# ACT instead of SyncE issues the load of the residual and the store of the result, at new places in the order

## The chip, the cores and the metric

The kernel runs on the 8 cores of one Trainium2 chip, each with one eighth of the batch. Each core has the engines TensorE (PE in the profile, its weight loads PEld), VectorE (DVE), ScalarE (ACT), GpSimd (POOL) and SyncE (SP), which here only issues DMAs. The metric is the device time of the slowest core in microseconds (us); the kernel before took 238.08 us, the median of 3 runs.

## The reference

Cross-attention with four separate groups of keys. All eight cores together have 64 elements of 256 rows and 320 columns; the context has 120 rows per element.

```python
residual = hidden_states                                  # 64 x 256 x 320
q = _heads(hidden_states @ to_q_w)                        # 20 heads of 16
h_txt = _sdpa(q, _heads(ehs_txt @ to_k_w), _heads(ehs_txt @ to_v_w))   # 77 keys
h_obj = _sdpa(...)                                        # 4 keys, own weights
h_oth = _sdpa(...)                                        # 4 keys, own weights
h_ip  = _sdpa(...)                                        # 35 keys, own weights
out = _merge(h_txt) + _merge(h_obj) + _merge(h_oth) + _merge(h_ip)
out = out @ to_out_w + to_out_b
out = (out + residual) / 1.0
```

Each `_sdpa` has its own softmax. The last line is what the change touches: the residual is the input `x` itself, and `out` is the result.

## The kernel before, in words

A core does 8 elements, numbered 0 to 7 (`b` in the code). The first part of the span prepares weights, keys and values of all elements. Then each element goes through stages: projection of the queries; copies of the queries in three bf16 parts into one stacked tile (`q_stack`, six DMAs of 192 KB, L502) and of the keys (`k_stack`, L490); scores on TensorE and their maxima on DVE; the maxima, turned, into the stack too (L512); scores again with the maxima taken off, and exponentials on ACT (L846); sums, their inverses, stacked by DMA (L520); normalising on DVE (L1011, a tile of TensorE times the exponentials); values times weights on TensorE (L683), in three pieces that ACT copies out (`copy_attention`, L892 and L893: `att_hi`, `t_raw`); and the projection of the output in two halves of 128 rows (L698 to L701).

At the end of an element stand four steps round the tile `xres`, which has two buffers used in turn (`HB` is 2, so element b uses the buffer of element b - 2):

- `load_residual`, L536: 320 KB of `x` into `xres`. From element 2 on it waits for `stored`, that is, until the result of element b - 2 has landed in memory.
- `add_bias` on POOL, L1133: adds the bias to the whole tile, after the load has landed.
- `finish` on DVE, L1013: adds one half of the projected output, after `biased`; the second half completes `out_done` for the element.
- `store_result`, L542: waits for both halves (`out_done`) and writes 320 KB of `xres` out.

The order of work on each engine is written out by tables of numbers. Each table gives, for each element, a planned point in time for a step; `at(OUTPUTS, 4)` is the planned point of the element's output projection plus 4. Each engine's program runs through the points from `BEGIN` to `END` and issues at each what is due; at one point, the order of the list `steps` decides. The numbers only set an order: an engine takes its instructions strictly one after another, and an instruction that waits for a semaphore holds up all behind it on that engine. A DMA is issued by the engine in whose order it stands, and takes its place in that engine's own DMA queue.

Of the kernel before, what the change touches and what calls it, by code (L numbers as in the profile page):

```python
# [98 lines left out]
OUTPUTS = (1246, 1510, 1635, 1809, 2002, 2116, 2323, 2681)  # L99
RESIDUALS = (594, 1035, 1453, 1605, 1726, 1903, 2047, 2156)  # L100


def at(origin, *steps):

    return tuple(tuple(t + step for t in origin) for step in steps)
# [38 lines left out]
BIAS_AT = at(OUTPUTS, -58)  # L144
O_AT = at(OUTPUTS, 0, 51)
FINISH = at(OUTPUTS, 35, 85)
OUT_STORE = at(OUTPUTS, 4)
RES_LOAD = at(RESIDUALS, 0)

WO_LOAD = -2857  # L150
SPLIT_AT = (315, 350)
# [39 lines left out]
def cross_attention(nc, source, out):  # L191
# [5 lines left out]
    with ctx:  # L197
# [19 lines left out]
        R, HB, PB = 3, 2, 3  # L217
# [219 lines left out]
        def _(sp):  # L437
# [95 lines left out]
                load_raw(WO)  # L533
                sp.dma_start(bias_sb[:, :], source["bias"]).then_inc(bias_in, 16)

            def load_residual(b, _):  # L536
                i = b % HB
                if b >= HB:
                    sp.wait_ge(stored[i], 16 * (b // HB))
                sp.dma_start(xres[:, i, :, :], source["x"][b:b + 1, :, :].rearrange("o (p h) c -> (o p) h c", h=2)).then_inc(xres_in[i], 16)  # L540

            def store_result(b, _):  # L542
                i = b % HB
                sp.wait_ge(out_done, 2 * b + 2)
                sp.dma_start(out[b:b + 1, :, :].rearrange("o (p h) c -> (o p) h c", h=2), xres[:, i, :, :]).then_inc(stored[i], 16)

            def iteration(now):
                steps = [
                    (X_LOAD, next_x),
                    (INV_STACK, stack_inverses),  # L550
                    (Q_LOAD, next_queries),
                    (K_LOAD, next_keys),
                    (V_LOAD, load_values),
                    (M_LOAD, stack_maxima),
                    (RES_LOAD, load_residual),
                    (OUT_STORE, store_result),
                ]
                for times, step in steps:
                    for b, x in due(times, now):
                        step(b, x)  # L560
                if now == WO_LOAD:
                    load_output_weights()
# [237 lines left out]
        def _(act):  # L800
# [84 lines left out]
            def copy_attention(b, c):  # L885
# [6 lines left out]
                nc.scalar.activation(att_hi[:, i, c, :], t_ps[:, 0:S], ACT.Copy)  # L892
                nc.scalar.activation(t_raw[:, :], t_ps[:, 0:S], ACT.Copy).then_inc(t_copied, 1)  # L893

            def iteration(now):
                steps = [
                    (EXPS, exponentials),
# [7 lines left out]
                    (MAX_HIGH, high_max),  # L905
                    (DEN_COPY, copy_den),
                    (MAX_MID, mid_max),
                ]
                for times, step in steps:
                    for b, x in due(times, now):  # L910
# [370 lines left out]
```

## Time and profile before

| what | value |
|---|---|
| median of 3 runs (lowest to highest) | 238.08 us (236.91 to 238.18) |
| the profiled execution's own time | 237.62 us |
| span of its slowest core (core 2) | 235.3 us |
| spans of the eight cores | 226.2 to 235.3 us |
| mean granted TensorE clock, core 2 | 0.949 of full speed |
| busy share PE, DVE, ACT, POOL | 83%, 61%, 53%, 49% |
| bytes moved by DMA, core 2 | 37.29 MB |

The profile is of one execution, on the slowest of its cores; the span runs from the first to the last instruction, and the rest of the execution's time lies around it. Busy shares are means over stages with different limits. ACTq and SPq are the queues in which ACT and SyncE issue DMAs; issuing is not counted as busy time of the engine.

### The profile page before, as it was taken

The page shows a single profiled execution, that of the slowest core. Times are in us where ns is not written, and L with a number is a line of the kernel's source. Part 1 is how long each engine was busy: PE and PEld are TensorE (multiplying, and loading weights), DVE is VectorE, ACT ScalarE, POOL GpSimd, SP SyncE. Part 2 cuts the span into 40 slices and gives each one's busy share as a digit, 9 for nine tenths or more (in the row PEclk, how much of TensorE's full clock was granted, in tenths as well). Part 3 has the DMA queues.
Part 4 walks back from the last instruction along what each step waited for, and adds up shares of the span by engine and source line. Part 5 has one row for each costly group of instructions (what it writes and reads, how often), then busy time and mean ns, then how long its engine had stood idle before and what let it go on. Part 6 is the DMA issues. An engine that isn't in the chain of part 4 may idle for free.

```text
span 235.3 us, 5065 instructions; the slowest of 8 cores (226.2 to 235.3 us)
## 1 busy us (share of the span) xinstructions
PE 195.2 (83%) x1887; PEld 153.0 (65%) x1887; DVE 144.2 (61%) x258; ACT 125.6 (53%) x287; POOL 114.6 (49%) x167
## 2 busy tenths in 40 slices
PE   0087898999719878789799999999999989999994
PEld 0076877988508556476597587877577756757553
DVE  1254333358534636544959797987998867778832
ACT  2347455315412777756846688686935856631230
POOL 0006663244621745647545878656633470747442
PEclk9999589999986999979859999999999999999999
DMA  5999944799992573964953934935734032312322
GB/s 120 242 304 307 259 139 133 203 302 256 208 218 73 148 183 88 223 185 116 230 135 101 264 114 114 224 108 152 197 107 128 22 106 85 114 58 92 111 59 111
DMA packets 33584, 37.29 MB, mean 159 GB/s; under 512 B 4124, under 2 KB 30452, under 8 KB 33560
## 3 DMA queue, kind: packets, MB, share of 16 engines
q1 hardware_dynamic: 32175, 35.56, 57.6%
q10 hardware_dynamic: 1385, 1.41, 1.9%
q8 instruction: 15, 0.25, 0.5%
q14 instruction: 9, 0.07, 0.1%
HBM read 16.49 MB, written 3.85 MB: 86 GB/s over the span
## 4 chain that ended last, share of the span: by engine, by line
PE 44%; DMA 23%; SPq 16%; DVE 6%; ACT 5%; issue 4%; POOL 0%; ACTq 0%
DMA q_stack<-q_part 12%; SPq L502 7%; PE t_ps L683 6%; DMA x_sb<-in_x_t 6%; PE r_ps L662 5%; SPq L490 5%; PE a_ps L623 5%; DMA txt_land<-in_ctx_txt 4%; PE b_ps L650 4%; PE t_ps L670 4%; PE q_ps L698 3%; PE q_ps L600 3%; PE a_ps L730 3%; PE q_ps L701 2%; DVE p_sb L1011 2%
## 5 line engine op out<-in xcount | busy, mean ns | idle before, releaser
L997 DVE TENSOR_REDUCE m_sb<-a_ps 128x8 f32<-128x616 f32 x80 | 46.2, 619 | 31.2 <-PE a_ps L623 31.1
L1011 DVE TENSOR_TENSOR p_sb<-r_ps,p_sb 120x512 f32<-120x512 f32 x80 | 51.8, 679 | 8.4 <-PE r_ps L662 8.0
L846 ACT ACTIVATE p_sb<-b_ps 120x512 f32<-120x512 f32 x80 | 45.7, 596 | 10.2 <-PE b_ps L650 9.9
L623 PE MATMUL a_ps<-k_stack,q_stack 96*128 96x120 bf16 x320 | 25.7, 228 | 10.1 <-DMA q_stack<-q_part 6.9
L650 PE MATMUL b_ps<-q_stack,k_stack 108*120 108x256 bf16 x160 | 29.9, 286 | 2.7 <-ACT p_sb L846 2.1
L662 PE MATMUL r_ps<-inv_stack,bcast_sb 96*120 96x256 bf16 x160 | 30.5, 286 | 1.9 <-DVE p_sb L1011 1.8
L1087 POOL TENSOR_TENSOR q_rest<-q_rest,q_part 128x256 f32<-128x256 f32 x24 | 16.9, 705 | 29.6 <-ACT q_rest L822 29.5
L623 PEld LDWEIGHTS a_ps<-k_stack,q_stack 96*128 96x128 bf16 x320 | 19.5, 103 | 17.6 <-DMA q_stack<-q_part 8.4
L1158 POOL TENSOR_TENSOR att_lo<-t_raw,att_hi 128x256 fp32r<-128x256 f32 x24 | 17.6, 733 | 20.3 <-ACT t_raw L893 20.1
L662 PEld LDWEIGHTS r_ps<-inv_stack,bcast_sb 96*120 96x120 bf16 x160 | 18.0, 136 | 9.2 <-DVE p_sb L1011 6.3
L600 PE MATMUL q_ps<-x_hi,wq_hi 128*128 128x256 f32 x66 | 21.2, 345 | 2.8 <-DVE wq_lo L1041 2.0
L650 PEld LDWEIGHTS b_ps<-q_stack,k_stack 108*120 108x120 bf16 x160 | 18.1, 138 | 7.3 <-ACT p_sb L846 5.9
L683 PE MATMUL t_ps<-p_sb,v_sb 120*32 120x256 f32 x320 | 22.2, 386 | 0.5 <-ACT t_raw L893 0.5
L1181 POOL TENSOR_TENSOR k_blk<-rest,k_blk 128x308 bf16<-128x308 f32 (+2 forms) x10 | 8.3, 832 | 26.2 <-ACT k_blk L944 26.2
L892 ACT ACTIVATE att_hi<-t_ps 128x256 fp32r<-128x256 f32 x24 | 9.2, 384 | 21.5 <-PE t_ps L683 17.7
L670 PE MATMUL t_ps<-p_sb,den_sb 120*32 120x256 f32 x320 | 18.9, 381 | 0.3 <-ACT t_raw L893 0.3
L821 ACT ACTIVATE q_part<-q_ps 128x256 bf16<-128x256 f32 x22 | 8.5, 386 | 18.9 <-PE q_ps L604 18.8
L1091 POOL TENSOR_TENSOR q_part<-q_rest,q_part 128x256 bf16<-128x256 f32 x24 | 16.6, 711 | 3.6 <-ACT q_part L830 3.6
L600 PEld LDWEIGHTS q_ps<-x_hi,wq_hi 128*128 128x128 f32 x66 | 14.6, 221 | 4.1 <-DVE wq_lo L1041 2.2
L1006 DVE RECIPROCAL inv<-den 128x256 f32<-128x256 f32 x8 | 14.0, 1744 | 1.5 <-ACT den L871 1.5
L698 PE MATMUL q_ps<-wo_lo,att_hi 128*128 128x320 f32 x42 | 14.1, 337 | 0.4 <-ACT m_t L863 0.3
L670 PEld LDWEIGHTS t_ps<-p_sb,den_sb 120*32 120x32 f32 x320 | 9.8, 109 | 6.7 <-issue 1.0
(134 smaller groups left out, 387.9 us busy)
## 6 DMA issues: line engine op xcount, KB each, us to landing
q_stack<-q_part SPq DMA_DIRECT2D x48, 192.0 KB, 3.5
k_stack<-k_blk SPq DMA_DIRECT2D x46, 90.0 KB, 2.2
x_sb<-in_x_t SPq DMA_DIRECT2D x8, 384.0 KB, 7.3
xres<-in_x SPq DMA_DIRECT2D x8, 320.0 KB, 3.0
out<-xres SPq DMA_DIRECT2D x8, 320.0 KB, 2.5
inv_stack<-inv_part SPq DMA_DIRECT2D x24, 64.0 KB, 2.2
txt_land<-in_ctx_txt SPq DMA_DIRECT2D x2, 616.0 KB, 11.4
q_stack<-m_t SPq DMA_DIRECT2D x24, 48.0 KB
```

Of the source, the lines that this page charges most:

```text
L600: nc.tensor.matmul(q, wq_hi[:, k, col], x_hi[:, k, :], start=(k == 0), stop=False)
L623: last = nc.tensor.matmul(a_ps[:, bank, j * NKEY:(j + 1) * NKEY], q_stack[0:NROW, i, at, half * P:(half + 1) * P], k_stack[0:NROW, i, at, ...
L650: last = nc.tensor.matmul(score_bank(n)[:, h, :], k_stack[:, i, at, :], q_stack[:, i, at, :], start=True, stop=True)
L662: last = nc.tensor.matmul(r[:, h, :], bcast_sb[:, 4 * (g // 4) + j, :], inv_stack[:, i, g % 4, :], start=True, stop=True)
L670: last = nc.tensor.matmul(t_ps[32 * j:32 * j + 32, 0:S], den_sb[:, g, :], p_sb[:, b % PB, n, :], start=(g == 0), stop=(g == G - 1), tile_p ...
L683: last = nc.tensor.matmul(t_ps[32 * j:32 * j + 32, 0:S], v_sb[:, i, n, :], p_sb[:, b % PB, n, :], start=(g % 2 == 0), stop=(g % 2 == 1 or ...
L698: nc.tensor.matmul(o[:, 0:C], att_hi[:, i, k, rows], wo_lo[:, k, :], start=(k == 0), stop=False)
L846: nc.scalar.activation(p_sb[:, b % PB, 2 * u:2 * u + 2, :], score_bank(PAIRS * b + u), ACT.Exp, scale=SCALE).then_inc(exp_done, 1)
L997: nc.vector.tensor_reduce(dst(first, first + 1), src[:, :, :, at:at + n], AX.X, ALU.max)
L1011: nc.vector.tensor_tensor(both, norm_bank(PAIRS * b + u), both, ALU.mult).then_inc(p_done, 1)
L1087: nc.gpsimd.tensor_tensor(q_rest[:, c, :], q_rest[:, c, :], q_part[:, 0, c, :], ALU.subtract).then_inc(q_left, 1)
L1158: nc.gpsimd.tensor_tensor(att_lo[:, i, c, :], t_raw[:, :], att_hi[:, i, c, :], ALU.subtract).then_inc(t_low, 1)
```

## The change

`load_residual` and `store_result` move, unchanged in what they wait for and signal, from SyncE's program into ACT's. Their planned points change too: the store from 4 to 115 after the point of the output projection, the load from a table of its own (`RESIDUALS`) to 170 ahead of that point. At one point of time both stand behind all other steps of ACT.

```diff
-OUT_STORE = at(OUTPUTS, 4)
-RES_LOAD = at(RESIDUALS, 0)
+OUT_STORE = at(OUTPUTS, 115)
+RES_LOAD = at(OUTPUTS, -170)
...
-            def load_residual(b, _):
-                i = b % HB
-                if b >= HB:
-                    sp.wait_ge(stored[i], 16 * (b // HB))
-                sp.dma_start(xres[:, i, :, :], source["x"][b:b + 1, :, :].rearrange("o (p h) c -> (o p) h c", h=2)).then_inc(xres_in[i], 16)
-
-            def store_result(b, _):
-                i = b % HB
-                sp.wait_ge(out_done, 2 * b + 2)
-                sp.dma_start(out[b:b + 1, :, :].rearrange("o (p h) c -> (o p) h c", h=2), xres[:, i, :, :]).then_inc(stored[i], 16)
...
-                    (RES_LOAD, load_residual),
-                    (OUT_STORE, store_result),
...
+            def load_residual(b, _):
+                i = b % HB
+                if b >= HB:
+                    act.wait_ge(stored[i], 16 * (b // HB))
+                act.dma_start(xres[:, i, :, :], source["x"][b:b + 1, :, :].rearrange("o (p h) c -> (o p) h c", h=2)).then_inc(xres_in[i], 16)
+
+            def store_result(b, _):
+                i = b % HB
+                act.wait_ge(out_done, 2 * b + 2)
+                act.dma_start(out[b:b + 1, :, :].rearrange("o (p h) c -> (o p) h c", h=2), xres[:, i, :, :]).then_inc(stored[i], 16)
...
+                    (RES_LOAD, load_residual),
+                    (OUT_STORE, store_result),
```

The orders of TensorE, DVE and POOL are the same before and after. On SyncE the sixteen instructions are gone and the rest keep their order. Three places show what happens on ACT. In the rows of the change, ACT's line numbers are 13 lower than before (`copy_attention` is L879 and L880, the new load L886, the new store L891).

First place: the load of element 0. Before, on SyncE, it stands behind the six query copies of element 3 (the fourth set):

```order
L490 DMA k_stack<-k_blk 16x8x360 x6
L502 DMA q_stack<-q_part 16x8x768 x6
L540 DMA xres<-in_x 128x640
L441 DMA x_sb<-in_x_t 128x768
L530 DMA v_land<-v_rows 77x320
```

In the change it stands on ACT between two copies of query parts (L817), which belong to element 5, whose query copies SyncE issues at that time:

```order
L833 ACTIVATE p_sb<-b_ps 120x512 [waits v_done,b_done]
L796 ACTIVATE x_hi<-x_sb 128x768 [waits x_in0,q_done]
L817 ACTIVATE q_part<-q_rest 128x256 [waits q_left]
L886 DMA xres<-in_x 128x640
L817 ACTIVATE q_part<-q_rest 128x256 [waits q_left]
```

So the load has moved to a later place, and into another queue.

Second place: the end of the program, elements 4 to 7. Before, on SyncE, the loads of elements 6 and 7 (L540) stand between stores (L545), and the last two stores follow each other:

```order
L520 DMA inv_stack<-inv_part 32x4x256 [waits i_hi,r_done]
L520 DMA inv_stack<-inv_part 32x4x256 [waits i_mid]
L520 DMA inv_stack<-inv_part 32x4x256 [waits i_lo]
L545 DMA out<-xres 128x640 [waits out_done]
L540 DMA xres<-in_x 128x640 [waits stored0]
L545 DMA out<-xres 128x640 [waits out_done]
L540 DMA xres<-in_x 128x640 [waits stored1]
L545 DMA out<-xres 128x640 [waits out_done] x2
```

In the change, on ACT, behind the last copies of elements 6 and 7 (`xres<-in_x` is the load of element 7, the `out<-xres` rows are the stores of elements 5, 6 and 7):

```order
L891 DMA out<-xres 128x640 [waits out_done]
L879 ACTIVATE att_hi<-t_ps 128x256 [waits t_low,o_done,v_done]
L880 ACTIVATE t_raw<-t_ps 128x256
L879 ACTIVATE att_hi<-t_ps 128x256 [waits t_low,v_done]
L880 ACTIVATE t_raw<-t_ps 128x256
L879 ACTIVATE att_hi<-t_ps 128x256 [waits t_low,v_done]
L880 ACTIVATE t_raw<-t_ps 128x256
L891 DMA out<-xres 128x640 [waits out_done]
L886 DMA xres<-in_x 128x640 [waits stored1]
L891 DMA out<-xres 128x640 [waits out_done]
```

The load of element 7 has moved from ahead of the store of element 6 to behind it.

Third place: the store of element 3 and the load of element 5. Before, on ACT, the copy of the sums (`den`) follows directly on a piece of the attention:

```order
L892 ACTIVATE att_hi<-t_ps 128x256 [waits t_low,o_done,v_done]
L893 ACTIVATE t_raw<-t_ps 128x256
L871 ACTIVATE den<-t_ps 128x256 [waits recip_done,d_done]
L892 ACTIVATE att_hi<-t_ps 128x256 [waits t_low,v_done]
L893 ACTIVATE t_raw<-t_ps 128x256
```

In the change both DMAs stand between them, the load with a wait for the landing of the store ahead of it (`stored1`):

```order
L879 ACTIVATE att_hi<-t_ps 128x256 [waits t_low,o_done,v_done]
L880 ACTIVATE t_raw<-t_ps 128x256
L891 DMA out<-xres 128x640 [waits out_done]
L886 DMA xres<-in_x 128x640 [waits stored1]
L858 ACTIVATE den<-t_ps 128x256 [waits recip_done,d_done]
L879 ACTIVATE att_hi<-t_ps 128x256 [waits t_low,v_done]
L880 ACTIVATE t_raw<-t_ps 128x256
```

The store of element 4 and the load of element 6 stand one behind the other in the same way, further on (between the first and the second piece of element 6). The store of element 1 and the load of element 3 have three activations between them.

## Rows read from the trace of the kernel before

**Rows 1.** The chain that ended last: shares by engine, then by line.

```profile
PE 44%; DMA 23%; SPq 16%; DVE 6%; ACT 5%; issue 4%; POOL 0%; ACTq 0%
DMA q_stack<-q_part 12%; SPq L502 7%; PE t_ps L683 6%; DMA x_sb<-in_x_t 6%; PE r_ps L662 5%; SPq L490 5%; PE a_ps L623 5%; DMA txt_land<-in_ctx_txt 4%; PE b_ps L650 4%; PE t_ps L670 4%; PE q_ps L698 3%; PE q_ps L600 3%; PE a_ps L730 3%; PE q_ps L701 2%; DVE p_sb L1011 2%
```

**Rows 2.** Waits of SyncE's queue: for whom, us in total, times, longest.

```profile
SPq L545 <- DVE xres L1018: 15.8, 5, 6.8
...
SPq L540 <- DMA out<-xres: 7.9, 5, 2.9
```

**Rows 3.** Timeline of SyncE's queue: start, us, instruction (load of element 2).

```profile
173.23 0.59 SPq L540 DMA_DIRECT2D xres<-in_x  x1
```

**Rows 4.** Timeline of ACT, with a DMA issue of its own (ACTq).

```profile
83.39 0.60 ACT L846 ACTIVATE p_sb<-b_ps 120x512 f32<-120x512 f32 x1 [0.16 <-PE b_ps L650]
83.61 0.32 ACTq L927 DMA_DIRECT2D v_rows<-v_raw  x1
83.88 0.59 ACT L846 ACTIVATE p_sb<-b_ps 120x512 f32<-120x512 f32 x1
```

**Rows 5.** Timeline of DVE, 219 to 236 us: the last halves of `finish` (L1018).

```profile
220.02 0.49 DVE L1018 TENSOR_TENSOR xres<-q_ps,xres 128x320 f32<-128x320 f32 x1 [0.49 <-PE q_ps L701]
...
229.39 0.49 DVE L1018 TENSOR_TENSOR xres<-q_ps,xres 128x320 f32<-128x320 f32 x1 [1.60 <-PE q_ps L701]
230.99 0.49 DVE L1018 TENSOR_TENSOR xres<-a_ps,xres 128x320 f32<-128x320 f32 x1 [1.11 <-POOL xres L1137]
232.09 0.49 DVE L1018 TENSOR_TENSOR xres<-a_ps,xres 128x320 f32<-128x320 f32 x1 [0.61 <-PE a_ps L701]
```

**Rows 6.** Timeline of ACT, the activations beside the new places.

```profile
180.65 0.38 ACT L871 ACTIVATE den<-t_ps 128x256 f32<-128x256 f32 x1 [1.72 <-PE t_ps L670]
...
183.06 0.39 ACT L892 ACTIVATE att_hi<-t_ps 128x256 fp32r<-128x256 f32 x1 [0.22 <-PE t_ps L683]
...
204.19 0.38 ACT L893 ACTIVATE t_raw<-t_ps 128x256 f32<-128x256 f32 x1
207.13 0.38 ACT L871 ACTIVATE den<-t_ps 128x256 f32<-128x256 f32 x1 [2.57 <-PE t_ps L670]
...
215.41 0.38 ACT L893 ACTIVATE t_raw<-t_ps 128x256 f32<-128x256 f32 x1
218.51 0.38 ACT L892 ACTIVATE att_hi<-t_ps 128x256 fp32r<-128x256 f32 x1 [2.72 <-PE t_ps L683]
...
221.12 0.38 ACT L893 ACTIVATE t_raw<-t_ps 128x256 f32<-128x256 f32 x1
```

**Rows 7.** DMA issues by line: queue, count, size, median us to landing.

```profile
out<-xres SPq DMA_DIRECT2D x8, 320.0 KB, 2.5
...
v_rows<-v_raw ACTq DMA_DIRECT2D x6, 160.0 KB, 6.8
```

**Rows 8.** The tile `xres`: landing of its sixteen transfers.

```profile
DMA to landing us min/median/max: 2.2/3.0/4.4
```

**Rows 9.** The chain in order of time, at the last query copy of element 5.

```profile
130.90 5.10 DMA q_stack<-q_part
```

**Rows 10.** Timeline of TensorE: what waits for these copies (idle in brackets).

```profile
136.05 0.59 PE L623 MATMUL a_ps<-k_stack,q_stack 96*128 96x120 bf16 x8 [0.27 <-DMA q_stack<-q_part]
```

**Rows 11.** Stretches of 1 us: busy by engine, granted TensorE clock, DMA share, GB/s.

```profile
113.00:114.00 1.00, 0.00 (x0) 0.00 (x0) 1.00 (x4) 0.66 (x2) 0.22 (x1) 1.00 1.02 275
...
117.00:118.00 1.00, 0.82 (x5) 0.42 (x4) 0.84 (x2) 0.98 (x2) 0.92 (x2) 0.50 0.97 220
...
130.00:131.00 1.00, 1.00 (x19) 0.74 (x12) 0.11 (x1) 0.38 (x1) 1.00 (x2) 1.00 1.05 278
```

**Rows 12.** Timeline of SyncE's queue: last load, last two stores.

```profile
222.73 0.33 SPq L540 DMA_DIRECT2D xres<-in_x  x1
229.91 3.04 SPq L545 DMA_DIRECT2D out<-xres  x2
```

**Rows 13.** Timeline of POOL: the bias of element 7.

```profile
229.33 1.56 POOL L1137 TENSOR_TENSOR xres<-xres,bias_sb 128x640 f32<-128x640 f32 x1
```

## The prediction

> **What bounds the kernel now.** The profiled execution took 237.62 us, of which 235.3 are the span of its slowest core, so 2.3 lie around it. The median of the three runs shown is 238.08, or 0.46 more; all sums below are made against 237.62. I read the chain that ended last first, by engine and by line [rows 1]. TensorE holds 44% of it, transfers 23%, SyncE's queue 16%, ACT's queue nothing. So SyncE's issue time is a real part of the path, and sixteen instructions taken out of that queue could be worth something. The same rows say which of its instructions are on the path: L502 and L490, the stacking of queries and keys. Neither L540 (load of the residual) nor L545 (store of the result) is among the lines named. Next comes SyncE's own waiting [rows 2]: it stood 15.8 us for `out_done` ahead of a store and 7.9 us for a landed store ahead of a load. Large sums, but a wait counts only where something held up behind it is late for the path, and neither line is in the chain. Last I read the end of the kernel, element 7, row by row, since there nothing follows that could absorb a delay.
>
> **What goes from SyncE.** Sixteen issues; one took 0.59 us [rows 3]. All of them at this price and on the path would be 16 x 0.59 = 9.4 us. I take 0, because none is in the chain, and keep one issue (0.6 us, for instance the one of [rows 3], which stands right ahead of a copy of the inverses) as the bound on the side of a gain.
>
> **What ACT pays for issuing.** ACT already issues a few DMAs. One of 0.32 us stands between two exponentials [rows 4]; the second exponential starts 0.49 us after the first, before the first's 0.60 us are over. So the issue lies beside the running activation and costs nothing. I take 0 for all sixteen as such; where ACT stands idle and there is no cover, one costs its 0.32, and this is counted below where it matters.
>
> **Stores that wait on ACT.** A store now stands in ACT's order and waits there for both halves of `finish` on DVE. For elements 0 to 5 that is long done or just done: the tightest I find is element 5, whose second half starts at 220.02 and ends at 220.51 [rows 5], while ACT comes to the store after the activation that starts at 221.12 [rows 6]. So six stores wait for nothing.
>
> **Loads that wait on ACT.** From element 2 on a load waits for the landing of the store two elements back, and everything behind it on ACT waits too. In three places store and load stand close together in ACT's new order. (a) Store 1 follows the copy that starts at 180.65 and load 3 stands ahead of the one at 183.06 [rows 6]. A store lands in 2.5 us [rows 7]: 180.65 + 2.5 + 0.32 for issuing the load = 183.47, so what follows is 0.41 late. (b) Store 3 and load 5 stand together between 204.19 and 207.13: 204.19 + 2.82 = 207.01, just in time. (c) Store 4 and load 6 between 215.41 and 218.51: 218.23, in time. Behind (a) stand `att_hi`, an exponential and the middle part of the maxima; TensorE is nearly always busy there, so I count it almost whole. Together 0.4. With a faster landing (2.2, the shortest of the sixteen transfers, [rows 8]) it is 0.1 or nothing; with the median of all sixteen, 3.0, it is 0.91 + 0.38 + 0.22 = 1.5. I stay near the lower end because the row for stores says 2.5.
>
> **Loads beside the query copies.** Load 0 was issued by SyncE in its own queue, behind a set of query copies. Now ACT issues it at about 129 us, in a second queue, while six copies of 192 KB are under way. The last of those takes 5.10 us to land and is in the chain [rows 9], and TensorE stands 0.27 us for it at 136.05 [rows 10]. The DMA engines are full there: share 1.05 at 278 GB/s [rows 11]. 320 KB at that rate are 1.2 us. If the copies go first, the load costs 0; if it is served wholly ahead of their end, 1.2. I take 0.5, below the middle, because part of the 1.2 can be served after the last copy. Load 2 does the same at about 168 us, but when most of its batch has gone: 0.2, bounds 0 and 1.2. Loads 1 and 3 to 7 fall between the sets of copies, where I count 0.
>
> **The tail, which decides.** In SyncE's order the load of element 7 came ahead of the store of element 6, and was issued at 222.73 [rows 12], 6.6 us before the bias that needs it was started. In ACT's order it comes behind that store (the second place of the order rows). Store 6 waits for the second half of `finish` of element 6, which starts at 229.39 and ends at 229.88 [rows 5]; SyncE issued it at 229.91 [rows 12]. So load 7 can't be issued before 229.91 + 0.33 for issuing the store + 0.05 between the two = 230.29. What hung on it: the bias on POOL, 1.56 us, which came behind other work of POOL's and started at 229.33 [rows 13] and ended at 230.89, and then two halves of `finish` at 230.99 and 232.09, the last ending at 232.58 [rows 5]. Now: 230.29, and 3.0 for landing (the median of the sixteen, [rows 8]) = 233.29; 0.1 until POOL starts, as DVE needed behind the bias; 1.56 of bias = 234.95; 0.1 and two halves of 0.49 back to back = 236.03. That is 3.45 us behind 232.58, and what follows (store, its landing, the end) is the same. I take 3.4. With the shortest landing, 2.2, it is 2.6; with the longest, 4.4, it is 4.8. TensorE's last work, which that second half at 232.09 followed at once, is then out of the path. Since the wait is on the element's own data, every core pays it, so it doesn't matter which core is the slowest.
>
> Sum: 237.62 + 3.4 (tail) + 0.5 + 0.2 (loads beside copies) + 0.4 (ACT waits) - 0 = 242.1.
>
> **The rivals.** First, the tail alone: what I count upstream is hidden or given back, 237.62 + 3.4 = 241.0. For it speaks that the upstream terms are small against idle time on ACT and DVE; against it that TensorE has little idle time behind 136 us.
>
> Second, full sharing: DMA engines serve two queues in turn, and the loads push the copies back by their whole time. 237.62 + 3.4 + 1.2 + 1.2 + 0.4 = 243.8. For it speaks that transfers of 160 KB on ACT's queue took 6.8 us to land in the busy first part [rows 7], far above the 3.0 that is the median of transfers of 320 KB later [rows 8]: the queues do share. It could cost more: TensorE stood idle from 113 to 114, and at 117 to 118 its granted clock was 0.50, half of full speed (1.2 of 2.4 GHz) [rows 11]; an idle time of 0.27 + 1.2 at 135 us is of that size. The Trainium skill (DMA: Bandwidth & Descriptors, section "Queues, rings and completion order") says that each DMA engine goes round-robin between the queues it has work for, packet by packet. By that rule the sum is this rival's. The trace agrees as far as the slow landings go; no run here shows the copies themselves beside a load on ACT's queue.
>
> Third, the other sign: SyncE's queue was the bound more than the chain shows, and its copies start earlier by what is taken out ahead of them. To end faster than before this must pay back 3.4 and the 1.1 upstream and then some: eight of the sixteen issues at 0.59 is the point from which it decides, and with ten it gives 237.62 + 3.4 - 5.9 = 235.1. Against it: no xres instruction in the chain, and SyncE itself waits 23.7 us for others in these two lines [rows 2]. The Trainium skill (same page, section "Issuing engines are not separate DMA queues") says that issuing from several engines saves only the sequencer's time; that is all this rival has to live on.
>
> Fourth, no change to speak of, about 238.5: the change doesn't move the path, because the load of element 7 lands quickly and SyncE's relief pays the rest. It needs a landing near 2.2 and three issues on the path.
>
> **How the numbers follow.** A measurement of this kernel can tell about 0.5%, or 1.2 us, from no change, so "same" reaches from 236.9 to 239.3. Chances: my forecast 46%, the tail alone 25%, full sharing 17%, no change 7%, SyncE's relief 5%. Slower: 46 + 25 + 17 = 88%; same 7%; faster 5%. The time I give is the forecast's, 242.1. The range: its low end is the tail alone with a landing 1.0 below my value (or one issue gained and a little less), 240.0; its high end is full sharing with 0.6 for the clock, 244.4. This leaves out the last two rivals and the far ends.
>
> **What will show it.** Right: on ACT's queue the load of element 7 right behind the store of element 6 near the end, POOL waiting for it for 3 us or more, both halves of the last `finish` back to back, and the end of the span 3.4 us further behind the last activation than before, on every core. The chain of waits then ends in DMA, POOL, DVE. Upstream: TensorE's idle time for the query copies near 136 us (0.27 before) grows by 0.5; ACT waits for a landed store ahead of load 3. Wrong: if POOL's last wait is under 2 us, the tail is mis-sized; if TensorE's last matmul comes earlier than 232 us, SyncE's relief is real; if it comes later than 234, the loads cost more upstream than I count, by sharing or through the clock.

## The result, and the profile after

The changed kernel took 244.01 us, the kernel before 237.50 beside it (medians of four runs each). The ratio leaves out one run of 255.35 us, in which cores 0 to 3 had a granted clock of 0.82 to 0.88, and is 1.0307 with an interval of 1.0254 to 1.036: about 7.3 us (0.0307 x 237.5). The forecast had 4.5 for the tail and the upstream terms together (242.1 against 237.62). The sign and the largest term were right; what lies upstream of the tail was far too small.

The page of the changed kernel shows nearly the same split by engine as [rows 1], and ACT's queue holds almost nothing of the chain:

```profile
PE 42%; DMA 24%; SPq 16%; issue 6%; ACT 5%; DVE 5%; POOL 1%; POOLq 1%; ACTq 0%; DVEq 0%
```

**The tail.** The rows that answer to [rows 5], on core 5, the slowest: the last `finish` of element 6 and the two halves of element 7 in DVE's timeline.

```profile
231.67 0.49 DVE L1018 TENSOR_TENSOR xres<-q_ps,xres 128x320 f32<-128x320 f32 x1 [1.60 <-PE q_ps L688]
237.38 0.89 DVE L1018 TENSOR_TENSOR xres<-a_ps,xres 128x320 f32<-128x320 f32 x2 [5.21 <-POOL xres L1137]
```

To [rows 13] answers the last bias in POOL's timeline:

```profile
235.74 1.53 POOL L1137 TENSOR_TENSOR xres<-xres,bias_sb 128x640 f32<-128x640 f32 x1 [4.10 <-DMA xres<-in_x]
```

And to [rows 12] the end of ACT's queue, with store 6, load 7 and store 7:

```profile
232.19 0.35 ACTq L891 DMA_DIRECT2D out<-xres  x1
232.58 0.44 ACTq L886 DMA_DIRECT2D xres<-in_x  x1
238.30 0.34 ACTq L891 DMA_DIRECT2D out<-xres  x1
```

Element 6 is finished at 231.67 + 0.49 = 232.16, the store goes out at once, load 7 behind it at 232.58, POOL stands 4.10 us for its landing, and the last finish ends at 237.38 + 0.89 = 238.27. From one end to the other that is 6.11 us; before it was 232.58 - 229.88 = 2.70 [rows 5]. So the tail costs 3.41 us, on the forecast's 3.4. On the other seven cores the stretch is 6.12 to 6.31 us.

**Upstream, at load 0.** ACT's timeline on core 5, where ACT issues load 0 (L886):

```profile
125.53 0.60 ACT L833 ACTIVATE p_sb<-b_ps 120x512 f32<-120x512 f32 x1
125.55 2.41 ACTq L886 DMA_DIRECT2D xres<-in_x  x1
126.01 0.85 ACT L796 ACTIVATE x_hi<-x_sb 128x768 fp32r<-128x768 f32 x1
126.74 0.43 ACT L817 ACTIVATE q_part<-q_rest 128x256 bf16<-128x256 f32 x1
128.01 0.42 ACT L817 ACTIVATE q_part<-q_rest 128x256 bf16<-128x256 f32 x1 [0.84 <-issue]
```

SyncE's queue at that time, with the copies of keys and of queries of element 5:

```profile
120.08 3.74 SPq L490 DMA_DIRECT2D k_stack<-k_blk  x6
125.72 4.55 SPq L502 DMA_DIRECT2D q_stack<-q_part  x6
```

The issue takes 2.41 us, not the 0.32 of [rows 4]; it is 1.97 to 2.52 on the eight cores. It begins with SyncE's six query copies, ends at 127.96, when three of them are out, and only then can ACT write the last part of the query (L817 at 128.01, 0.84 us idle before). SyncE's last three copies wait for that part: its six take 4.55 us, where they took 3.71 to 4.04 before. On TensorE the idle time in the row of [rows 10] has grown from 0.27, the most on any core before, to 1.14 us:

```profile
134.97 0.59 PE L610 MATMUL a_ps<-k_stack,q_stack 96*128 96x120 bf16 x8 [1.14 <-DMA q_stack<-q_part]
```

On seven of eight cores it is 0.60 to 1.85 us.

**Upstream, at load 1.** This one I had counted at nothing. ACT issues it at once (0.34 us), while SyncE's three copies of the maxima (L512) go out; TensorE needs these for the scores of `b_ps`. ACT's queue, core 5:

```profile
153.69 0.34 ACTq L886 DMA_DIRECT2D xres<-in_x  x1
```

SyncE's queue:

```profile
153.54 3.01 SPq L512 DMA_DIRECT2D q_stack<-m_t  x3
```

TensorE, which stands still for 2.13 us ahead of those scores:

```profile
160.82 0.40 PE L637 MATMUL b_ps<-q_stack,k_stack 108*120 108x256 bf16 x2 [2.13 <-issue]
```

"issue" here means that the row before it names no releaser. The program's wait there is for the landing of the L512 copies, so I read it as that; the experiments below bear it out. Six of eight cores have such idle time (0.59 to 2.13 us), none has it in the trace before.

**The clock.** What follows that idle time on core 5, in stretches of 1 us (columns as in [rows 11]; the granted clock stands behind the five engines):

```profile
158.00:159.00 1.00, 0.69 (x11) 0.48 (x9) 0.69 (x2) 0.66 (x2) 0.00 (x0) 1.00 0.76 173
159.00:160.00 1.00, 0.00 (x0) 0.00 (x0) 1.00 (x3) 0.00 (x0) 0.97 (x2) 1.00 0.63 171
160.00:161.00 1.00, 0.18 (x2) 0.21 (x3) 0.01 (x1) 0.00 (x0) 0.38 (x1) 1.00 0.44 120
161.00:162.00 1.00, 1.00 (x10) 1.00 (x9) 0.52 (x1) 0.74 (x2) 0.00 (x0) 0.88 0.65 172
162.00:163.00 1.00, 1.00 (x7) 1.00 (x7) 0.77 (x2) 0.16 (x1) 0.00 (x0) 0.50 0.29 86
163.00:164.00 1.00, 1.00 (x9) 0.94 (x8) 0.00 (x0) 0.77 (x3) 0.04 (x1) 0.50 0.00 0
164.00:165.00 1.00, 1.00 (x13) 0.56 (x14) 0.55 (x1) 1.00 (x3) 1.00 (x2) 0.50 0.00 0
```

TensorE does nothing at 159 to 160 and little in the next; from 161.8 on it is granted 0.50 (1.2 of 2.4 GHz) for 3.4 us while it is busy throughout, which loses it 1.7 us of work. Core 5 so pays 2.13 + 1.7 here, though other work can make some of it good. Between 128 and 200 us the clock falls on none of the eight cores before, and on five of them after (0, 2, 3, 4 and 5; on cores 0 and 3 twice).

**A measure for upstream.** One stretch holds all of this and none of the tail: from SyncE's first `k_stack` copy of element 5 (120.08 above) to the end of element 6's finish (232.16). Its mean over the eight cores is 106.8 us before and 110.9 after, so 4.1 upstream and, by the same mean, 3.5 in the tail; together 7.6, against the 7.3 of the times. The mean of a single profile scatters: a kernel that is the same upstream as the one before (the first experiment) has 107.8, so upstream is 3 to 4.

### The profile page after: what moved, and what is told of

The parts are those of the page before. It is cut to its first block, busy times and chain, and to the rows that moved or that the text cites. A ratio compares the mean times of both kernels' runs of the same rounds, so it can differ in the third digit from the quotient of the medians.

```text
span 241.0 us, 5065 instructions; the slowest of 8 cores (228.1 to 241.0 us)
## 1 busy us (share of the span) xinstructions
PE 196.0 (81%) x1887; PEld 153.7 (64%) x1887; DVE 144.3 (60%) x258; ACT 125.7 (52%) x287; POOL 114.3 (47%) x167
## 4 chain that ended last, share of the span: by engine, by line
PE 42%; DMA 24%; SPq 16%; issue 6%; ACT 5%; DVE 5%; POOL 1%; POOLq 1%; ACTq 0%; DVEq 0%
DMA q_stack<-q_part 11%; PE t_ps L670 7%; DMA txt_land<-in_ctx_txt 6%; PE a_ps L610 6%; PE r_ps L649 6%; DMA x_sb<-in_x_t 5%; PE t_ps L657 5%; PE b_ps L637 5%; SPq L502 5%; SPq L490 4%; SPq L444 3%; PE q_ps L587 3%; PE q_ps L685 3%; PE q_ps L591 2%; PE q_ps L688 2%
## 5 line engine op out<-in xcount | busy, mean ns | idle before, releaser
L610 PEld LDWEIGHTS a_ps<-k_stack,q_stack 96*128 96x128 bf16 x320 | 20.0, 105 | 18.4 <-DMA q_stack<-q_part 8.9
L879 ACT ACTIVATE att_hi<-t_ps 128x256 fp32r<-128x256 f32 x24 | 9.2, 384 | 21.8 <-PE t_ps L670 18.0
L587 PEld LDWEIGHTS q_ps<-x_hi,wq_hi 128*128 128x128 f32 x66 | 14.1, 214 | 3.9 <-DVE wq_lo L1041 2.1
```

The lines of the kernel that those rows point to most:

```text
L587: nc.tensor.matmul(q, wq_hi[:, k, col], x_hi[:, k, :], start=(k == 0), stop=False)
L610: last = nc.tensor.matmul(a_ps[:, bank, j * NKEY:(j + 1) * NKEY], q_stack[0:NROW, i, at, half * P:(half + 1) * P], k_stack[0:NROW, i, at, ...
```

## The experiments

All are made by moving points in the two tables `OUT_STORE` and `RES_LOAD`; what is computed stays the same. "The stretch" is the measure just given, "falls" the number of cores on which the clock falls between 128 and 200 us.

| kernel | ratio to before, interval | stretch, us | falls |
|---|---|---|---|
| before | | 106.8 | 0 |
| after | 1.0307 [1.0254, 1.036] | 110.9 | 5 |
| e1_load7_late | 1.0191 [1.0104, 1.0278] | 107.8 | 0 |
| e2_load7_early | | 109.7 | 3 |
| e3_load0_quiet | 1.0296 [1.0176, 1.0416] | 108.5 | 3 |
| e4_all_mended | 1.0037 [0.9989, 1.0084] | 107.5 | 0 |
| g1_load0_back | 1.0107 [1.0071, 1.0142] | 107.7 | 0 |
| g2_load1_back | 1.0047 [0.9995, 1.0099] | 108.8 | 1 |
| g5_load2_back | 0.9995 [0.9949, 1.0041] | 107.9 | 3 |
| g3_store0_back | 0.9981 [0.9936, 1.0025] | 107.4 | 0 |
| g4_no_landing_waits | 1.0039 [0.9987, 1.0091] | 107.5 | 0 |
| h3_load7_back | 1.0105 [1.0042, 1.0167] | 107.4 | 0 |
| k2_behind_third | 1.0268 [1.0128, 1.0407] | 110.6 | 4 |
| k1_same_place | | 109.7 | 5 |
| h2_issue_probe | | 106.8 | 0 |
| m1_in_keys | | 107.2 | 0 |
| m2_between | | 107.7 | 0 |

The stretches of e2 and g2 are those of executions of 241.28 and 240.16 us, far above the shortest of the same kernels (235.95 and 236.03), so they count for less than the others. The last four kernels have one run each: 238.95, 234.92, 239.91 and 236.75 us, from the top. Single runs of the kernel before lie between 234 and 241, so these four are read by their rows.

### The tail by itself

e1_load7_late leaves everything on SyncE and only moves load 7 behind store 6; e2_load7_early is the changed kernel with load 7 alone moved ahead of store 6.

```diff
-RESIDUALS = (594, 1035, 1453, 1605, 1726, 1903, 2047, 2156)
+RESIDUALS = (594, 1035, 1453, 1605, 1726, 1903, 2047, 2511)
```

> The kernel before with one number changed: SyncE issues the load of element 7 behind the store of element 6, as ACT does in the change. Theory (the tail is 3.4 us of the loss, whoever issues it): 1.4% slower than before, about 241.4 against 238.0, with POOL waiting some 4 us for the last load on every core and the end of the last half of finish 6.1 us behind the end of element 6's (2.7 before). Rival (the late load costs only in company with what ACT's waits do): under 0.5%.

```diff
-RES_LOAD = at(OUTPUTS, -170)
+RES_LOAD = ((1076, 1340, 1465, 1639, 1832, 1946, 2153, 2260),)
```

> The change with one number changed: ACT issues the load of element 7 behind the first piece of element 7 and so ahead of the store of element 6. Theory: the tail's 3.4 us come back, ratio to the kernel before 1.0307 - 0.0143 = 1.016, about 241.8; the idle times of TensorE near 133 and 159 us and the falls of the granted clock behind them stay. Rival (all of the loss is the tail): ratio 1.00, about 238.

The first makes the kernel before slower by 1.9%. POOL's last bias there, core 1:

```profile
233.66 1.53 POOL L1137 TENSOR_TENSOR xres<-xres,bias_sb 128x640 f32<-128x640 f32 x1 [4.32 <-DMA xres<-in_x]
```

DVE's last halves on the same core:

```profile
229.35 0.49 DVE L1018 TENSOR_TENSOR xres<-q_ps,xres 128x320 f32<-128x320 f32 x1 [1.60 <-PE q_ps L701]
235.29 0.89 DVE L1018 TENSOR_TENSOR xres<-a_ps,xres 128x320 f32<-128x320 f32 x2 [5.44 <-POOL xres L1137]
```

So 6.34 us from end to end here (6.13 to 6.28 on the others), whichever engine issues. In the second kernel the same stretch is 2.71 (core 4, DVE), and POOL doesn't wait for the load:

```profile
233.60 0.49 DVE L1018 TENSOR_TENSOR xres<-q_ps,xres 128x320 f32<-128x320 f32 x1 [1.60 <-PE q_ps L688]
235.21 0.49 DVE L1018 TENSOR_TENSOR xres<-a_ps,xres 128x320 f32<-128x320 f32 x1 [1.11 <-POOL xres L1137]
236.31 0.49 DVE L1018 TENSOR_TENSOR xres<-a_ps,xres 128x320 f32<-128x320 f32 x1 [0.61 <-PE a_ps L688]
```

On all eight cores it is 2.70 to 2.71. Its four runs took 235.95, 241.28, 241.83 and 242.98 us, too far apart for a ratio: the first is the time of the kernel before (235.86 beside it), the others are 2.3 to 3.0% above that, so the times bear out neither the 1.016 expected nor the rival's 1.00. The rows show the upstream idle time still there without the tail: up to 1.40 us for the query copies of element 5 and up to 1.97 ahead of the scores.

### All at quiet places, and load 0 alone

```diff
-RES_LOAD = at(OUTPUTS, -170)
+RES_LOAD = ((1000, 1340, 1465, 1639, 1832, 1946, 2153, 2511),)
```

> The change with one number changed: ACT issues the load of element 0 some 5 us earlier, ahead of the query copies of element 5 instead of among them. Theory: issuing it takes 0.35 us in place of 2.0 to 2.5, TensorE's idle time ahead of the scores of element 5 near 133 us falls from 0.6-1.9 to 0.3 or less on every core, the fall of the granted clock behind it goes; 1 to 2 us less than the change, ratio to before 1.023 to 1.027. The idle time near 159 us stays. Rival A (the issue is slow because ACT's queue was idle for 30 us before): still 2 us and more. Rival B (falls of the clock are chance): no difference beyond noise, and falls at the old place.

```diff
-OUT_STORE = at(OUTPUTS, 115)
-RES_LOAD = at(OUTPUTS, -170)
+OUT_STORE = ((1400, 1625, 1750, 1924, 2117, 2231, 2438, 2796),)
+RES_LOAD = ((1000, 1180, 1530, 1639, 1832, 1946, 2153, 2260),)
```

> The change with all five places changed that the theory blames: loads of elements 0, 1 and 2 and the store of element 0 in stretches where the DMA engines are nearly empty, the load of element 7 ahead of the store of element 6. Theory (places cost, not the engine that issues): the time of before, 237 to 239, ratio 0.995 to 1.005; no idle time above 0.5 us near 133 or 159 us. Rival (ACT's issuing and waiting cost by themselves, with three loads still right behind a store): 240 or more, ratio above 1.008.

With all sixteen still on ACT but five of them at points between SyncE's sets of copies or, for load 7, ahead of store 6 (e4), the loss is gone: 1.0037, an interval that holds 1 and leaves room for 0.8% at most. So it is the places that cost, not the engine that issues. It isn't faster than before either: taking sixteen issues out of SyncE's order is worth nothing here that can be measured. In e3 load 0's issue is 0.38 us on all cores, and TensorE's idle time near 131 us is gone on seven of eight; that at the scores of element 5 (up to 1.02) and for the copies of element 7 (up to 2.55) stays, and the time hardly falls: 1.0296, where 1.023 to 1.027 was expected (the intervals overlap).

### One transfer back at a time

Each of these is e4 with one place of the change restored; the last but one instead moves loads 3, 5 and 6 behind the landing that they wait for. The line of e4 that is replaced is the last one above, so only the new line is shown.

```diff
+RES_LOAD = ((1076, 1180, 1530, 1639, 1832, 1946, 2153, 2260),)
```

> The mended version (the fourth kernel above) with one thing put back: the load of element 0 where the change has it, among the query copies of element 5. Theory: its issue takes 2.0 to 2.5 us on ACT on every core (0.37 in the mended version), TensorE stands 0.5 to 1.9 us for the query copies near 130 us on most cores (none in the mended version); 0.5 to 1.5 us more than the mended version, ratio to before 1.006 to 1.010. Rival (a slow issue is hidden by ACT's spare time): 2 us of issue, but no idle time on TensorE and no more time.

```diff
+RES_LOAD = ((1000, 1340, 1530, 1639, 1832, 1946, 2153, 2260),)
```

> The mended version with one thing put back: the load of element 1 where the change has it, beside the copies of the turned maxima of element 5. Theory (320 KB on ACT's queue hold up the three small copies, for which the scores of element 5 wait): TensorE idle 0.5 to 2 us ahead of those scores near 155 us on most cores; 0.5 to 1.5 us more. Rival (the store of element 0, issued 1.3 us later, is what holds them up): no idle time there, time of the mended version.

```diff
+RES_LOAD = ((1000, 1180, 1465, 1639, 1832, 1946, 2153, 2260),)
```

> The kernel with every transfer on ACT at a quiet place, with load 2 alone back at 1465, where the change has it. Theory (load 2 shares the DMA engines with the stacking copies of element 7): TensorE's idle time for those copies near 165 us is 0.5 to 2 us on most cores, and the time is 0 to 1 us above that of the kernel with quiet places (ratio to before 1.003 to 1.008). Rival (a load of a residual there is hidden, and the idle time near 165 us in the changed kernel came from load 0's and load 1's delays upstream): no such idle time above what the kernel before has on three cores (0.66 to 0.92 us), ratio 1.00 to 1.004.

```diff
+RES_LOAD = ((1000, 1180, 1530, 1639, 1832, 1946, 2153, 2511),)
```

> The kernel with every transfer on ACT at a quiet place, with load 7 alone back at 2511, behind store 6. Theory (the tail is a term by itself): POOL waits 4.0 to 4.3 us for the last load on all cores, the last finish ends 6.1 us behind element 6's, and the ratio to before is 1.014 to 1.019. Rival (the tail overlaps with delays upstream, so that the terms don't add): below 1.010.

```diff
+RES_LOAD = ((1000, 1180, 1530, 1650, 1832, 1980, 2170, 2260),)
```

> The mended version with the three loads that ACT has right behind a store (elements 3, 5, 6) placed later, so that the store has landed when ACT comes to them. Theory of the prediction (these waits cost 0.4 us): ACT no longer stands for a landed store; 0 to 0.4 us less than the mended version. Rival (SyncE's relief is worth something once nothing of this kind costs): faster than before, ratio under 0.995.

```diff
+OUT_STORE = ((1361, 1625, 1750, 1924, 2117, 2231, 2438, 2796),)
```

> The mended version with one thing put back: the store of element 0 where the change has it, 1.3 us behind the place of the load of element 1. Theory of the load: no idle time of TensorE ahead of the scores of element 5 near 155 us beyond 0.3, ratio as the mended version, 1.00. Rival (the store does it): idle 0.5 to 2 us there and 0.5 to 1.5 us more. If neither run shows the idle time, it takes both together.

Load 0 alone brings its long issue back on all cores (1.95 to 2.48 us), idle time for `q_stack` of 0.53 to 1.44 on seven of eight, and 1.0107. Load 1 alone (g2) brings idle time ahead of the scores on all eight cores, the largest on core 5, TensorE:

```profile
160.18 0.40 PE L637 MATMUL b_ps<-q_stack,k_stack 108*120 108x256 bf16 x2 [1.88 <-issue]
```

A fall of the clock follows there; the stretch grows by 1.3 over e4's, but it comes from the longest of the ten runs, and the ratio can't be told from e4's. Store 0 gives no such idle time, so it is load 1 that the copies of the maxima meet. Load 2 alone gives idle time of 0.56 to 1.39 for element 7's copies on five cores (before: 0.66 to 0.92 on three), and no time that can be told. The landing waits cost nothing that can be told, with intervals of half a per cent, 1.2 us, to either side.

The tail alone is 1.0105, less than the 1.014 expected, though its interval reaches from 1.0 us up to 4.0 (0.0042 and 0.0167 x 237.3); 3.4 us lies in it and in e1's. POOL waits 4.15 to 5.64 us, above the 4.0 to 4.3 expected on three cores, most on core 6, where the issue of load 7 alone took 1.59 us.

Loads 0 and 2 alone move the stretch by 0.2 and 0.4, within its scatter. With load 0 quiet and loads 1 and 2 in place (e3) it is 108.5, and with all three in place (after, e2) 110.9 and 109.7. By this measure load 0 is worth more in company than alone; by the times it is the other way round, 0.7% alone (1.0107 against e4's 1.0037) and 0.1% in company (1.0307 against e3's 1.0296), each uncertain by half a per cent or more. So whether the terms simply add isn't shown.

Falls of the clock come on no core with load 0 alone (g1), on one with load 1 alone (g2), on three with load 2 alone (g5), on five in k1, on three to five with two or three loads in the change's places (e3, e2, after).

### What load 0 does: the held issue, or the shared engines?

Five kernels, all e4 with other places for loads 0 to 2 (again the new line alone).

```diff
+RES_LOAD = ((1020, 1238, 1530, 1639, 1832, 1946, 2153, 2260),)
```

> The kernel with every transfer on ACT at a quiet place, but load 0 at 1020, while SyncE issues its six copies of k_stack for element 5, and load 1 at 1238, beside the first copies of q_stack for element 6. Theory (an issue on ACT takes long wherever SyncE issues a run of stacking copies back to back): load 1's issue takes 1.5 to 2.5 us, and load 0's 1.5 to 3.8. Rival (only the place of load 0 in the changed kernel, or only copies of q_stack, make the issue long): 0.3 to 0.4 us for one of the two or for both.

```diff
+RES_LOAD = ((1000, 1252, 1426, 1639, 1832, 1946, 2153, 2260),)
```

> The kernel with every transfer on ACT at a quiet place, but loads 1 and 2 at 1252 and 1426: between ACT's second and third low part of the query of elements 6 and 7, the place that load 0 has for element 5 in the changed kernel. Theory (an issue of ACT is held while SyncE issues the q_stack copies, which the second low part has just released): both issues take 1.5 to 2.5 us, the third low part comes late, and TensorE's idle time for q_stack near 150 and 165 us is 0.5 to 2 us. Rival (something about load 0 alone, as the state of its queue or of the chip at that time): 0.33 to 0.40 us for both.

```diff
+RES_LOAD = ((1080, 1256, 1430, 1639, 1832, 1946, 2153, 2260),)
```

> The kernel with every transfer on ACT at a quiet place, but loads 0, 1 and 2 directly behind ACT's third low part of the query of elements 5, 6 and 7, one or two instructions later than load 0 stands in the changed kernel. Theory (an issue of ACT is held for as long as SyncE issues q_stack copies): the issues still take 1.5 to 3 us, but no low part stands behind them, so SyncE's copies are not held up, TensorE's idle time for q_stack near 131 us is below 0.5 us on most cores, and the ratio to before is 1.00 to 1.006. Rival (the issue is long only at the start of the run of q_stack copies): 0.33 to 0.40 us here. Second rival (it is the shared DMA engines that make the stacking copies late, not ACT's order): idle time of 0.5 to 1.5 us for q_stack on most cores as behind the place of the changed kernel, ratio 1.007 to 1.014.

```diff
+RES_LOAD = ((1030, 1180, 1530, 1639, 1832, 1946, 2153, 2260),)
```

> The kernel with every transfer on ACT at a quiet place, but load 0 at 1030, in the middle of SyncE's six copies of k_stack for element 5, some 3.5 us ahead of its place in the changed kernel. Theory (the hold begins with the query copies of element 5): issue in 0.34 to 0.40 us. Rival (the hold lasts until a fixed event, SyncE's third copy of q_stack, wherever it starts): 4 to 6 us. The load then lands beside the query copies in part, so their time from issue to landing is between 3.5 us (alone) and 4.5 (beside a load).

```diff
+RES_LOAD = ((1060, 1180, 1530, 1639, 1832, 1946, 2153, 2260),)
```

> The kernel with every transfer on ACT at a quiet place, but load 0 at 1060, behind ACT's first low part of the query of element 5, between SyncE's copies of k_stack and those of q_stack. Theory (the hold begins with the query copies): 0.34 to 0.40 us, but query copies that land 4.0 to 4.7 us after their issue instead of 3.5, and TensorE idle for q_stack 0.5 to 1.5 us on most cores, since the load shares the DMA engines with them. Rival (fixed event): 2.5 to 3.5 us. Second rival (without a hold of ACT's low part there is no cost): copies in 3.5 us and no idle time above 0.5.

My theory of the held issue fell in part: h2's load 1 goes out in the middle of a run of `k_stack` copies in 0.34 to 0.36 us, and k1's loads 1 and 2 in 0.33 to 0.35. In k1 only load 2 met the query copies in time, 0.07 to 0.78 us behind the first of element 7; load 1 went out 0.9 to 2.5 us ahead of element 6's. m1 and m2, earlier in the same stretch as load 0, take 0.38. Of loads 0 to 2, only load 0 beside the query copies of element 5 has its issue held: 1.07 to 1.54 us in k2, 1.95 to 2.52 at the change's own place.

k2 shows that the copies are late without the held query part too. No query part stands behind load 0 there; both activations of L817 are through before its issue ends, and SyncE issues its six copies without a break (3.80 us). ACT, core 5:

```profile
122.50 1.21 ACTq L886 DMA_DIRECT2D xres<-in_x  x1
122.80 0.73 ACT L817 ACTIVATE q_part<-q_rest 128x256 bf16<-128x256 f32 x2
```

SyncE's queue, core 5:

```profile
121.93 3.80 SPq L502 DMA_DIRECT2D q_stack<-q_part  x6
```

TensorE waits for the copies all the same, 1.14 us here and 0.96 to 2.48 on seven cores, again near 167 us (1.13 to 2.55 on all eight), and the kernel loses 2.7% without any tail. That is above both ranges expected (at most 1.4% by sharing), and it isn't load 0's alone: all three loads stand beside query copies here, where the change has two. The reason stands in the rows of DMA issues of the stretch in which the six copies are issued (last column: median us from issue to landing). The kernel before, core 1:

```profile
q_stack<-q_part SPq DMA_DIRECT2D x6, 192.0 KB, 3.5
```

k2, core 5:

```profile
q_stack<-q_part SPq DMA_DIRECT2D x6, 192.0 KB, 5.1
xres<-in_x ACTq DMA_DIRECT2D x1, 320.0 KB, 5.5
```

The changed kernel, core 4:

```profile
q_stack<-q_part SPq DMA_DIRECT2D x6, 192.0 KB, 4.5
x_sb<-in_x_t SPq DMA_DIRECT2D x1, 384.0 KB, 6.4
xres<-in_x ACTq DMA_DIRECT2D x1, 320.0 KB, 6.3
```

In the median of the six, the copies for element 5 land 3.5 us after issue on every core before, 3.9 to 4.7 with load 0 back (g1), and 4.4 to 5.1 in k2. In the changed kernel it is 3.5 to 4.5; core 4, shown, is the highest. So the copies are served late beside a load on the other queue. For the load itself this isn't shown: of its 5.5 and 6.3 us, 1.2 and 2.0 are the held issue, and at its place in e4 it took 4.5 to 5.7, in the kernel before 4.1 to 4.3.

k1 shows late copies at element 7 without any hold. Core 7, ACT's issue of load 2, then TensorE:

```profile
158.43 0.33 ACTq L886 DMA_DIRECT2D xres<-in_x  x1
```

```profile
168.59 0.59 PE L610 MATMUL a_ps<-k_stack,q_stack 96*128 96x120 bf16 x8 [2.77 <-DMA q_stack<-q_part]
```

The copies land in 4.7 us there, in 4.2 to 4.7 on all cores, and TensorE stands 1.48 to 2.77 us. The stretch of k1, 109.7, and its five falls are nearly those of the change, with load 0 out of the way and no issue held, though in one run only. At element 6 the copies in k2 are as late (4.2 to 5.2), but TensorE stands 0.15 us at most: a late copy costs only where TensorE comes close behind it.

A load issued some 3.6 us ahead of the copies (m1) leaves them at 3.5 to 3.6, one issued 2.4 us ahead (m2) too on six cores, at 3.8 and 4.3 on two, so that m2's expectation (4.0 to 4.7 on most cores) was missed. The load landed in 2.9 to 4.2 us there, so it was under way beside the copies for 0.5 to 1.7 us only.

In the changed kernel sharing and the held issue come together. SyncE's six copies take 4.13 to 4.68 us to issue, because the fourth waits for the held query part. On core 6 the issue of load 0 is the longest of all (2.52), but the copies land in 3.5 us, and TensorE stands 0.06 us. On cores 2 and 5 they land in 3.6 and 3.8, and it stands 1.71 and 1.14, so the held part counts too. How the two divide isn't shown.

## Why the prediction was wrong, point by point

- **The tail, which decides.** Right in mechanism and size: 3.45 worked out, 3.41 measured on core 5; e1 shows it without the change of engine.
- **Loads beside the query copies.** This is the step that failed first: I took 0.5 for load 0 and 0.2 for load 2, "below the middle, because part of the 1.2 can be served after the last copy". The copies land 0.4 to 1.2 us later in the median with load 0 alone (g1), 0.9 to 1.6 in k2, 0 to 1.0 in the change, and load 0 alone costs 0.7% (1.7 us) more than e4. The rival of full sharing, with 1.2 for a load, is nearer to the rows. That its 243.8 comes so near to 244.01 is in part luck: it had nothing for load 1 and 0.4 for ACT's waits. For load 2 alone 0.2 isn't refuted: g5 is at 0.9995, and TensorE's idle time for its copies is 0.73 in the mean of the cores, 0.42 before. The Trainium skill (DMA: Bandwidth & Descriptors, section "Queues, rings and completion order") has the DMA engines go round-robin between queues; the trace agrees, 3.5 us becoming 4.4 to 5.1 beside a load on the other queue.
- **"Loads 1 and 3 to 7 fall between the sets of copies, where I count 0."** Wrong for load 1. It doesn't meet the query copies, but the three copies of the maxima, which TensorE needs at once: 0.50 to 1.88 us of idle time on all cores from this load alone. I had counted with one kind of copy only.
- **What ACT pays for issuing.** Zero for all sixteen was wrong for one: load 0 took about 2 us more than the 0.32 of [rows 4], and a query part stood behind it. k2 and k1 show that TensorE waits for late copies without this delay too, so it adds to the loss rather than makes it.
- **The clock.** I put 0.6 for it into the high end only. After 128 us a fall costs up to 1.7 us of TensorE's work, and five cores had one or two.
- **Stores that wait on ACT.** Right: stores 0 to 5 go out 0.33 to 3.24 us after the second half of `finish` has ended, on every core.
- **Loads that wait on ACT.** Right in mechanism; whether it costs time isn't shown. 0.4 was taken for load 3, ahead of which ACT does wait. ACT's rows of the changed kernel, core 5 (they answer to the first two lines of [rows 6]):

```profile
183.01 0.35 ACTq L891 DMA_DIRECT2D out<-xres  x1
...
185.25 0.33 ACTq L886 DMA_DIRECT2D xres<-in_x  x1
185.69 0.39 ACT L879 ACTIVATE att_hi<-t_ps 128x256 fp32r<-128x256 f32 x1 [0.50 <-PE t_ps L670]
```

TensorE's piece that this copy needs:

```profile
184.27 1.07 PE L670 MATMUL t_ps<-p_sb,v_sb 120*32 120x256 f32 x16
```

The same piece before, core 2:

```profile
181.92 1.07 PE L683 MATMUL t_ps<-p_sb,v_sb 120*32 120x256 f32 x16
```

The piece is done at 185.34, and the copy starts 0.35 us later; before, it was 0.07 (181.92 + 1.07 to 183.06). So ACT is late by 0.28 us here, on the forecast's 0.41. But moving loads 3, 5 and 6 out of their waits (g4, 1.0039) can't be told from leaving them (e4, 1.0037), and a cost of 0.4 us, or 0.2%, is too small for these intervals. At loads 5 and 6 what ACT has to do next waits for TensorE anyway, as (b) and (c) said (on core 6 load 5 was 0.2 late). These are store 3, load 5 and what follows on core 5 (they answer to the third and fourth line of [rows 6]):

```profile
206.21 0.35 ACTq L891 DMA_DIRECT2D out<-xres  x1
206.48 0.38 ACT L880 ACTIVATE t_raw<-t_ps 128x256 f32<-128x256 f32 x1
209.00 0.34 ACTq L886 DMA_DIRECT2D xres<-in_x  x1
209.44 0.38 ACT L858 ACTIVATE den<-t_ps 128x256 f32<-128x256 f32 x1 [2.58 <-PE t_ps L657]
```

- **What goes from SyncE.** Right at 0: no kernel with all sixteen issues on ACT was faster than before by its interval. The third rival's 235.1 leaves out the 1.1 upstream that it says must be paid back; with it the sum is 236.2.

Of what the prediction named as signs, POOL's wait (4.10 against "3 us or more"), the last halves back to back and the end of the span (3.4 to 3.7 us further behind the last activation on every core) came true; of the signs against it, the last output product lay at 234.03, so just past the 234 that was to say "the loads cost more upstream than I count". The sum as measured: 3.4 in the tail and 3 to 4 upstream, where 1.1 had been counted. In the terms of the sum, what failed is 0.5 for load 0, nothing for load 1 and nothing for the clock; the runs showed late query copies, late copies of the maxima and falls of the clock in their place. How the 3 to 4 us divide among them stays open: by the ratios loads 0, 1 and 2 alone are worth 1.7, 0.2 and -1.0 us over e4, each uncertain by a microsecond or more.

## What to carry to other kernels

A DMA that moves to another engine's queue stops waiting its turn behind the copies that it used to follow and is served beside them: look up every copy in flight at the new place that an engine will soon stand for, small ones too, and put down the load's whole transfer time for each, 1.2 us here; with one load out of place, TensorE stood up to 1.4 us (g1) and 1.9 us (g2). Then ask whether the engine is already close behind; at element 6 it wasn't, and late copies cost it nothing. The move between engines by itself cost nothing that could be measured here, once the transfers stood between the sets of copies. And in an engine with a strict order, the last load must not stand behind the last store but one.

## What the runs showed of the hardware

An issue of a load that takes 0.33 to 0.45 us on ACT nearly everywhere else took 1.07 to 2.52 us while SyncE issued the six query copies of element 5, and ended when two or three of them were out.

The Trainium skill (Perfetto Trace Analysis, section "DMA Instruction — HWDGE (DVE, Sync)") says that two sequencers share one block that generates descriptors, that it is locked for one instruction, and that the wait for the lock is part of the bar in the profile. ACT's rows at element 5 fit that, but no run here shows the lock itself, and it can't be the whole account, since some issues are long with no other engine's issue beside them. One is load 7 in h3, core 6, issued on ACT when SyncE had nothing left to issue:

```profile
227.04 1.59 ACTq L886 DMA_DIRECT2D xres<-in_x  x1
```

SyncE's issues show the same. In h2, core 5, the three `k_stack` issues beside ACT's load take 3.18 us, the three just ahead 1.84. ACT's queue there:

```profile
140.28 0.34 ACTq L886 DMA_DIRECT2D xres<-in_x  x1
```

SyncE's queue there:

```profile
136.89 1.84 SPq L490 DMA_DIRECT2D k_stack<-k_blk  x3
...
139.41 3.18 SPq L490 DMA_DIRECT2D k_stack<-k_blk  x3
```

But that isn't ACT's doing: in the kernel before, with no issue on ACT beside them, the same three take 2.17 to 3.18 us. Core 4:

```profile
139.25 3.18 SPq L490 DMA_DIRECT2D k_stack<-k_blk  x3
```

What makes single issues of SyncE and ACT long at such places stays open, and so does why ACT is held at element 5 on every core and not at elements 6 and 7.
